# Later inputs loaded in step 4, output weights loaded first of three, last attention output gated into another buffer

## The edit

The input load of sequence b + 3 moves in the SyncE queue from the end of body b to just behind the first copy of its attention output (step 4). In the last attention body the load of W3 moves behind that of W2; W1 stays third. The gated attention output of the last sequence goes into the attention buffer `attn` instead of `h_raw`. The first feed-forward body then transposes the next normalised input at tile m = 4 instead of m = 7, as the other bodies do, and ScalarE modulates it at m = 5 instead of m = 8, behind the attention sums of seven sequences instead of eight.

```diff
--- before.py
+++ after.py
@@ -111,6 +111,7 @@
         hada = wkr_raw[:, 0:P]
 
         y_gated = h_raw[:, :, :].rearrange("p a (t d) -> p (a t) d", d=D)
+        y_last = attn[:, :, :].rearrange("p a (t d) -> p (a t) d", d=D)
         gate_sign, gate_row = inv[0:B, 0, :], inv[0:B, 1, :]
 
         def layer(*tensors):
@@ -311,7 +312,7 @@
                     slice(J * HD * (g % 2), J * HD * (g % 2 + 1)), slice(one, two + 1, two - one))
 
         max_row = lambda g: stack[g][MROW:MROW + 1, :, 0, :]
-        transpose_at = lambda first_body: HT - 1 if first_body else 4
+        TRANSPOSE_AT = 4
         TAIL_OUT_AT = HT - 2
 
         NORMALISE_AT = [(7, 0), (7, 2), (8, 0), (8, 2), (11, 0)]
@@ -394,17 +395,18 @@
                     load_stack(k.b, NG - 1, k.prev)
                 if k.prev:
                     spread_inverses(k.b - 1, 1)
-                if k.ffn:
-                    sp.wait_ge(stack_loaded[NG - 1], LOADED * B)
-                    sp.dma_start(w3_raw[:, :, :], w3t.rearrange("(t p) h -> p t h", p=P)).then_inc(w_loaded[1], 16)
                 if k.prev:
                     wait(sp, attn_lo_done, DT * (k.b - 1) + 1)
                 if k.cur:
                     part_pv(k.b, 0)
+                if k.cur and k.b + 3 < B:
+                    load_x(k.b + 3)
                 if k.ffn:
                     sp.wait_ge(sc_full, TILES * k.b + J * TT)
                     sp.dma_start(w2_raw[:, :, :], w2t.rearrange("(t p) d -> p t d", p=P)).then_inc(w_loaded[2], 16)
                 if k.ffn:
+                    sp.wait_ge(stack_loaded[NG - 1], LOADED * B)
+                    sp.dma_start(w3_raw[:, :, :], w3t.rearrange("(t p) h -> p t h", p=P)).then_inc(w_loaded[1], 16)
                     sp.dma_start(w1_raw[:, :, :], w1t.rearrange("(t p) h -> p t h", p=P)).then_inc(w_loaded[0], 16)
                 if k.kinds == FIRST:
                     sp.wait_ge(consts, 2)
@@ -432,8 +434,6 @@
                     sp.wait_ge(w_lo_done, 1)
                     sp.dma_start(hada[:, :], hada_in).then_inc(hada_sb, 16)
                     sp.wait_ge(gates_sent, 16)
-                elif k.b + 3 < B:
-                    load_x(k.b + 3)
 
             on(sp, body)
 
@@ -658,7 +658,7 @@
                         pe.wait_ge(pv_copied, NG * B)
                         for i, bank in enumerate((MISC, PVB)):
                             project_out(bank, i).then_inc(tail_full, 1)
-                    if m == transpose_at(first_body) and nxt:
+                    if m == TRANSPOSE_AT and nxt:
                         wait(pe, out_free, TT * b)
                         wait(pe, xn_done, 2 * (n + 2))
                         for t2 in range(DT):
@@ -811,9 +811,9 @@
                         half = slice((m - 1) * HT // 2, m * HT // 2)
                         act.wait_ge(fw_stage, 6)
                         nc.scalar.copy(w2_hi[:, half, :], w2_raw[:, half, :]).then_inc(w2_hi_done, 1)
-                    if m == transpose_at(first_body) + 1 and nxt:
+                    if m == TRANSPOSE_AT + 1 and nxt:
                         if first_body:
-                            act.wait_ge(x1_done, 2 * B)
+                            act.wait_ge(x1_done, 2 * (B - 1))
                         else:
                             act.wait_ge(res_done, TT * b)
                         wait(act, mod_copied, b + 1)
@@ -898,7 +898,7 @@
                 if i == 0:
                     wait(dve, gate_loaded, 16 * (n + 1))
                 ga = gate_now[:, :].rearrange("p (o d) -> p o d", o=1).to_broadcast([P, 2, D])
-                nc.vector.tensor_tensor(y_gated[:, 2 * i:2 * i + 2, :], ps[:, bank, :].rearrange("p (t d) -> p t d", t=2),
+                nc.vector.tensor_tensor((y_last if n == B - 1 else y_gated)[:, 2 * i:2 * i + 2, :], ps[:, bank, :].rearrange("p (t d) -> p t d", t=2),
                                         ga, ALU.mult).then_inc(y_gated_done, 1)
 
             def butterfly(stage):
@@ -1074,7 +1074,7 @@
 
                 wait(pool, y_gated_done, 2 * n + i + 1)
                 here = x[:, n, 2 * i:2 * i + 2, :]
-                nc.gpsimd.tensor_tensor(here, here, y_gated[:, 2 * i:2 * i + 2, :], ALU.add).then_inc(x1_done, 1)
+                nc.gpsimd.tensor_tensor(here, here, (y_last if n == B - 1 else y_gated)[:, 2 * i:2 * i + 2, :], ALU.add).then_inc(x1_done, 1)
 
             def copy_rope(n, g, before, heads=J):
```

## The computation

```
# x: 8 x 512 x 256; 16 heads of 16; hidden width 1024; modulation from c, per sequence
h = layernorm(x) * (1 + ca) + sa
x = x + ga * attention(h)          # low-rank q and kv, a rope part for every head, softmax, w_out
h = layernorm(x) * (1 + cb) + sb
hidden = fwht(silu(h @ W1.T) * (h @ W3.T))
x = x + gb * (hidden @ W2.T)
```

## The kernel as it stood

| | before |
|---|---|
| median of 3 runs (lowest to highest) | 837.79 us (836.51 to 838.44) |
| profiled execution, its own time | 842.96 us |
| profiled execution, span of its trace | 841.1 us |
| PE, DVE, ACT, POOL busy | 801.7, 519.1, 457.8, 385.6 us |
| share of the chain that ended last: PE, DMA, ACT, DVE | 79%, 10%, 5%, 2% |

### Profiler output for the unedited kernel

One profiled execution on the slowest core, in us unless ns is written; L12 is line 12 of the kernel. 1 busy time (PEld: TensorE's weight loads), 2 busy tenths in 40 slices (PEclk: granted clock), 3 DMA queues, 4 the chain that ended last, 5 costly groups with the idle time before them and its releaser, 6 DMA issues.

```text
span 841.1 us, 12425 instructions
## 1 busy us (share of the span) xinstructions
PE 801.7 (95%) x4324; PEld 549.0 (65%) x4324; DVE 519.1 (62%) x926; ACT 457.8 (54%) x854; POOL 385.6 (46%) x299
## 2 busy tenths in 40 slices
PE   4689989999999999999999998998999999999997
PEld 4345545655655655655655654468898988989887
DVE  2768857868868878778778775574424334253332
ACT  3237667677677677687687685663234242342321
POOL 4263555575564575565566561435423424224111
PEclk9759989999999999999999999999999999999999
DMA  5760654664564664664544645110101001001000
GB/s 179 97 93 24 82 84 74 85 90 81 76 92 76 92 96 73 89 93 76 85 70 74 88 70 172 28 27 7 33 1 31 31 0 31 0 31 31 0 32 26
DMA packets 40529, 52.99 MB, mean 63 GB/s; under 512 B 12360, under 2 KB 23880, under 8 KB 40480
## 3 DMA queue, kind: packets, MB, share of 16 engines
q1 hardware_dynamic: 39984, 51.75, 36.6%
q10 hardware_dynamic: 496, 0.62, 0.5%
HBM read 16.39 MB, written 4.47 MB: 25 GB/s over the span
## 4 chain that ended last, share of the span: by engine, by line
PE 79%; DMA 10%; ACT 5%; DVE 2%; issue 1%; POOL 1%; SPq 1%; ACTq 0%; POOLq 0%; DVEq 0%
PE ps L501 28%; PE ps L617 14%; PE ps L527 12%; PE ps L609 11%; PE ps L677 11%; DMA stack<-neg_max 8%; ACT probs L754 2%; PE ps L507 1%; PE ps L562 1%; DMA stack<-parts 1%; DMA w_raw<-w2t 1%; ACT h_hi L700 1%; ACT neg_max L785 1%; DMA wmod_sb<-wmod 1%; DVE maxima L957 1%
## 5 line engine op out<-in xcount | busy, mean ns | idle before, releaser
L957 DVE TENSOR_REDUCE maxima<-ps 128x1 f32<-128x512 f32 x512 | 320.5, 682 | 105.6 <-PE ps L609 105.1
L754 ACT ACTIVATE probs<-ps 128x512 f32<-128x512 f32 x512 | 273.5, 607 | 123.8 <-PE ps L617 123.6
L617 PE MATMUL ps<-stack 97*128 97x512 f32 x512 | 218.9, 431 | 12.9 <-DMA stack<-neg_max 11.8
L609 PE MATMUL ps<-stack 96*128 96x512 f32 x512 | 210.0, 417 | 6.1 <-DMA stack<-parts 5.2
L617 PEld LDWEIGHTS ps<-stack 97*128 97x128 f32 x512 | 97.6, 192 | 148.0 <-ACT probs L754 59.4
L527 PE MATMUL ps<-probs,v_ones 128*32 128x512 f32 x1024 | 138.1, 612 | 0.0
L804 ACT ACTIVATE silu_sb<-ps 128x512 f32<-128x512 f32 x64 | 38.2, 597 | 165.6 <-PE ps L501 165.6
L1084 POOL CAST stack<-rope_rows 48x4096 fp32r<-48x4096 f32 (+1 forms) x32 | 113.0, 3544 | 19.8 <-DMA rope_rows<-r_hi 19.6
L609 PEld LDWEIGHTS ps<-stack 96*128 96x128 f32 x512 | 100.4, 197 | 29.0 <-DVE maxima L957 7.4
L1006 DVE TENSOR_TENSOR hid<-ps,silu_sb 128x512 f32<-128x512 f32 x64 | 44.2, 691 | 93.4 <-PE ps L501 86.7
L1061 POOL TENSOR_TENSOR h_lo<-h_raw,h_hi 128x512 fp32r<-128x512 f32 x32 | 40.7, 1283 | 89.3 <-ACT h_hi L700 89.0
(11 more groups left out here) (112 smaller groups left out, 998.7 us busy)
## 6 DMA issues: line engine op xcount, KB each, us to landing
stack<-parts SPq DMA_DIRECT2D x95, 256.0 KB, 7.3
x<-x_in SPq DMA_DIRECT2D x8, 512.0 KB, 8.8
attn<-pv_sb SPq DMA_DIRECT2D x32, 128.0 KB
inv<-inv_dram SPq DMA_DIRECT2D x16, 256.0 KB
out<-x SPq DMA_DIRECT2D x7, 512.0 KB, 3.1
gate_now<-gates_dram SPq DMA_DIRECT2D x16, 128.0 KB, 4.1
wmod_sb<-wmod SPq DMA_DIRECT2D x1, 1024.0 KB, 10.3
w_raw<-w3t SPq DMA_DIRECT2D x1, 1024.0 KB, 6.3
```

The source lines that it names most:

```text
L609: nc.tensor.matmul(ps[:, MAXB + max_turn[at], :], stack[mg][0:MROW, j, 0, qt * P:(qt + 1) * P], stack[mg][0:MROW, j, 1, :], start=True, st ...
L617: nc.tensor.matmul(ps[:, SCB + sc_turn[at], :], stack[g][0:MROW + 1, j, 1, kt * P:(kt + 1) * P], stack[g][0:MROW + 1, j, 0, :], start=True ...
L754: nc.scalar.activation(probs[:, s % 2, j, :], ps[:, SCB + sc_turn[J * s + j], :], ACT.Exp, scale=SCALE).then_inc(exp_done, 1)
L957: nc.vector.tensor_reduce(out=maxima[mg % 2][:, qt, j:j + 1], in_=ps[:, MAXB + max_turn[at], :], axis=AX.X, op=ALU.max).then_inc(max_free, 1)
```

## Measured

Faster: a run takes 0.64% less time than it did.

| | before | after |
|---|---|---|
| median, runs of the first chip | 838.12 us | 832.49 us |
| lowest to highest | 836.51 to 839.24 | 831.99 to 833.46 |
| ratio, 95% interval | | 0.9936 [0.9917, 0.9955] |
| profiled execution: its own time, span | 842.96, 841.1 us | 833.46, 831.6 us |
| PE busy | 801.7 us | 795.5 us |

The change gave 5.6 us on this chip. The two profiled executions are 9.5 us apart, since that of before was slower than its median run, so a difference between the two traces is no measure of the gain by itself.

What follows compares the result with a forecast made beforehand. TensorE was taken as the limit in both stages, so only its stops and lower clock count. 3.8 + 2.2 + 1.2 - 1.0 = 6.2 us less, 837.8 - 6.2 = 831.6 us, range 828.0 to 835.5 us.

Steps and rivals of the forecast that it cites:

- the two other parts: End of the first feed-forward body, 3.8 us less, and the W2 load in the last attention body, 2.2 us less.
- The input loads: Starts of bodies: 1.2 us saved of 11.8 us of waits for maxima, against 1.0 us of new waits.
- The new waits at step 8: Input load in step 4, near the maxima row of step 6: 1 us of new waits over five bodies.
- The feed-forward boundary: End of first feed-forward body: earlier transposes and modulation remove the output products' wait, 2.1 + 1.7 = 3.8 us less.
- The 1.7 us for the clock: First feed-forward body's 96 output products: 13.23 us at clock 0.87 against 11.51 in the next body; 1.7 us less.
- The load of W2: Without W3 ahead, W2 lands 1 to 1.5 us sooner and most of TensorE's 1.6 us wait goes; 2.2 us less.
- The fear that W3 and W1 behind W2 hold up the maxima of step 6: Last attention body: 2 us lost, part of the 842.6 us case with input-load delays in five bodies; slower had chance 0.04.

## Review

### Why the prediction came out right in the total and wrong in its parts

The largest cause of the gain: the input load at the end of an attention body no longer stands in front of the small transfer of row maxima that TensorE waits for at the start of the next body. Most of that is one place, between the first body (body 0) and the second (body 1). At the end of body 0 the 512 KB load was issued 2.4 us before the 8 KB of maxima; TensorE stopped 2.30 us, and the granted clock was 0.65 and then 0.50 in the two windows of 4 us from 116 us on, in which the stop ends. A clock of 0.50 is the lower of the two levels, 1.2 GHz instead of 2.4. From the maxima of step 14 (of the 16 steps of a body) to those of step 2 of the next it took 18.2 to 20.1 us in the five traces with that load in its old place, and 14.2 to 15.3 us in the five with it moved; stops of 2.3 to 3.0 us and a lowered clock stood in all of the first five, stops of at most 1.1 us and a full clock in all of the others. Moving the five loads alone took 7.7 us off 842.15 by the ratio (0.9909 [0.9884, 0.9935]), the first of them alone 3.5 us (0.9958 [0.9929, 0.9988]). On one chip the whole change took 833.07 us and the whole change with the loads put back 836.91 us, against 841.48 before: 3.8 us for the loads, 4.6 for the two other parts together.

The Trainium skill, DMA: Bandwidth & Descriptors, section "Issuing engines are not separate DMA queues", says that transfers started by different engines "ultimately run on the same 16 DMA engines and interleave with each other". By that rule the maxima, issued by ScalarE, get no way around SyncE's load. The traces agree: the 8 KB landed 6.76 to 7.49 us after issue behind that load (five traces), and 4.96 to 5.57 us after it with the load gone (the four in which TensorE still hung on them).

Point by point:

- The total. 831.6 us was predicted, 6.2 us less; 832.49 us was measured, 5.6 us less. In a later comparison on another chip the same pair was 8.4 us apart (0.9894 [0.9862, 0.9926], against 0.9936 [0.9917, 0.9955]; the intervals just overlap). That the total fits so closely is luck: the loads were put 3.6 us too low, the two other parts some 2.3 us too high, and the rest lies in the spread between chips and executions.
- The input loads. The prediction gave them 1.2 us of saved waits less 1.0 us of new ones, 0.2 us together. **This is the step that failed.** They are worth 3.8 us on top of the rest and 7.7 us alone. The wait itself was priced about right: the waits for maxima fell by 1.5 us between the two traces. The slower clock behind the wait was left out, although the prediction counted such a loss at the other two stops. Of the 4.2 us by which the stretch from body 0 to 1 is shorter after the change, 1.3 us are the shorter stop and 2.9 us lie outside it. The windows of the kernel before show the clock (0.95 over 110 to 176 us), and the prediction took nothing from it. The new waits at step 8, for the maxima of step 6, put at 1.0 us, didn't come: from the maxima of step 6 to those of step 10 in body 1 it is 14.80 us before and 14.80 after, and in none of the five bodies is it over 0.01 us longer after. From step 2 to step 6 three bodies are 0.3 us longer in the trace after (16.86, 16.74 and 16.92 us in bodies 2 to 4, against 16.54, 16.42 and 16.57), but this isn't shown to come from the loads: with the weights' order alone changed and the loads in their old place it is 16.83, 16.86 and 16.79.
- The feed-forward boundary. With the transposes and the modulation of the next input three tiles earlier, the prediction said, the stop of 2.1 us at the output products of the first feed-forward body and the 1.7 us of lower clock behind it would go, 3.8 us. Both went: 11.51 us for the 96 products instead of 13.23. But TensorE now stops 1.2 us at tile 4, where GpSimd has not finished the normalised input. The term was mis-sized by that wait. From the last maxima transfer to the end of the output products it is 60.34 us before and 57.86 after, 2.5 us less, and this part alone gave 2.5 us (ratio 0.997 [0.9948, 0.9993]). The 1.7 us for the clock were no fixed price either: with the late transposes, the 96 products took 13.2 us in four traces, but 11.75 us in two (the loads alone moved, the first load alone moved), behind a stop of 2.1 to 2.2 us in all six. In those two the stretch was 59.62 and 58.86 us, so there the early transposes would have been worth 1.8 and 1.0 us, not 2.5. In the first body VectorE does the last butterflies of W2 ahead of the statistics, so GpSimd gets them late: in the trace of before it had the input ready at 567.9 us, which the old place of the transposes, 577.8 us, never felt and tile 4 does.
- What made the stop at the output products. With the buffer kept apart but the transposes late, the output products waited 2.12 us and took 13.24 us, as before. So the place of transposes and modulation made the stop. Whether tile 4 could do with the old buffer wasn't tried.
- The load of W2, the output weights, in the last attention body. The prediction counted 2.2 us: W2 lands sooner without W3 ahead, and the 1.6 us stop goes with some of the clock. It does land sooner, in 5.8 us instead of 7.4, and the stop was in none of five traces with W2 first. But it was in only three of five with W3 first, and the order of the weights alone gave 0.9986 [0.9962, 1.0009]. From the maxima of step 2 to those of step 10 in the last body, where both stops of that stretch lie, the mean is 31.8 us with W3 first and 30.8 with W2 first, each over five traces with a spread of 3 us. Much of the spread is the clock behind the stop for maxima at step 4, which comes ahead of the issue of W2: with W2 first the stretch is 29.6 to 30.0 us in the three traces where the clock stayed full there, and 31.8 and 32.8 us in the two where it fell. By its middle the term was about twice too large, and the interval holds both nothing and 2.2 us; it was read from one trace in which the stop for W2 happened to be there. The fear that W3 and W1 behind W2 hold up the maxima of step 6 came true in a small way: TensorE stopped 0.51 and 0.38 us for them in two of the five traces with W2 first, and in none of the five with W3 first.
- The parts overlap. The loads alone gave 7.7 us and the rest 4.6 us, but the whole change 8.4 us, and 5.6 us on the first chip. One reason is in the traces: in that of the loads moved alone the stop for W2 and the low clock at the output products, which the other two parts are meant to remove, were gone too. How much of the rest is scatter of the low clock between executions stays open; the kernel before alone ran from 835.9 to 844.9 us on one chip. Part of the scatter lies ahead of all that was changed: the maxima of step 2 in body 0 were issued at 64.4 to 67.6 us in the ten traces, 65.84 before and 67.63 after.

### What to carry to other kernels

Look at what a large transfer is issued ahead of, not only at when its own data are needed: a small transfer that the limiting engine waits for a few microseconds later, from another queue too, pays for it. Price a stop of the limiting engine as the idle time and the slower stretch behind it together, and go through the windows of the whole trace for a granted clock below 1, since the costliest place may have no large row in the list of waits. When the whole matches a forecast, check the parts: here one was 3.6 us too low and two were together 2.3 us too high.

### What the runs showed of the hardware

- At the start of the second body TensorE stopped 2.3 to 3.0 us, having been busy throughout 108 to 112 us, and a lower granted clock followed in each of the five traces with the first load unmoved; stops of up to 1.1 us there, in the other five, left it at 1.00. In that of before the stretch was 5.5 us longer than the undisturbed 13.9 us, so the slow stretch cost more than the 2.30 us of the stop itself. Stops of 1.4 to 2.2 us later in the kernel were followed by it in some traces and not in others. At step 4 of the last attention body the clock stayed 1.00 behind 1.52, 1.56, 1.76 and 1.79 us, and fell behind 1.44 us (0.66, with the loads alone moved), 1.70, 1.91 and 2.10 us.
- The Trainium skill, TensorE: Matmul & The Clock Gate, section "Part 1: The HAM clock gate (the 'warmup' mystery)", calls the number of slow matmuls at the start of a kernel "run-variable" for the same kernel. The traces show the like for stops in the middle of one, with each trace from another kernel but the same code at the place: behind the stop of 2.1 to 2.2 us at the output products the 96 products took 13.2 us in four traces and 11.75 us in two, and the stretch from body 0 to 1, with the load unmoved, took 18.15 to 20.07 us.
- An 8 KB transfer took 4.6 to 7.5 us from issue to landing where TensorE hung on it (4.8 to 6.8 in the trace of before). At the start of the second body the same 8 KB took 6.76 to 7.49 us behind the 512 KB load and 4.96 to 5.57 us without it, so what else is under way counts, not only the size. What it would take with nothing else under way wasn't measured.
